# Attention contexts normalised in the row work, one store per set, stacks loaded whole, values one score later

## The chip, the cores and the metric

One core of one Trainium2 chip runs the whole program. The metric is the device time of one execution in microseconds. Engines: TensorE (PE, PEld for its weight loads), VectorE (DVE), ScalarE (ACT), GpSimd (POOL) and SyncE (SP, which only issues DMAs here).

## What is computed

Two transformer layers on 1024 tokens of width 512, all in float32. Layer 0: attention, then a router mix. Layer 1: attention, then a mixture of 16 experts plus a shared one. Each attention has 32 query heads of 16 and 8 key/value heads and, for these sizes, a causal mask:

```python
scores = jnp.einsum('bqhd,bkhd->bhqk', q, k) * SM_SCALE
scores = jnp.where(mask[None, None], scores, jnp.finfo(scores.dtype).min)
probs = jax.nn.softmax(scores, axis=-1)
ctx = jnp.einsum('bhqk,bkhd->bqhd', probs, v).reshape(B, S, HIDDEN)
out = jnp.einsum('bsh,oh->bso', ctx, w_dense) + b_dense
```

Around each part stand layer norms and residual sums.

## The kernel before

`first_phase` norms the input, projects layer 0's q, k and v and rotates q and k. Each result is split into three bf16 parts (`pieces`), which SyncE stores to DRAM (L209 to L213): per quarter of the tokens three stores of 128 KB for each of two q chunks (`q_part`) and three of 64 KB for k (`k_part`).

`core_phase` (from L557) runs both attentions. Its unit is a *set*: one key/value head with its 4 query heads, for tokens 0 to 511 (kind 0), 512 to 767 (kind 1) or 768 to 1023 (kind 2); 8 heads, 3 kinds and 2 layers make 48 sets. A set has 12, 12 or 16 *scores*, in packs of 4. For each score TensorE makes 512 columns or fewer of transposed scores (`score`, L1366), ScalarE takes the exponential into `pt` (L944), GpSimd zeroes the masked part of a diagonal pack (`causal`, L839), and TensorE multiplies the pack by the values (`values`, L1386) into `psO`. v has a 17th column of ones, so row 16 of each 32-row strip of `psO` holds the sum of the exponentials. The maxima that the exponentials need are computed two sets ahead: TensorE `unit` (L1338, L1341), VectorE `unit_max` (L1103), GpSimd `split_maxima`, a turn on TensorE (L1394), ScalarE `take_rows` (L952), and SyncE `rows`, which puts them into rows 96 to 98 of the stack (L704).

The operand `stack` holds 96 rows, products of the bf16 parts, for one set in each of 4 slots. `load(X)` (L677) fills it from DRAM with 9 DMAs for kind 0 and 6 for the others, most with a broadcast.

The division by the row sum goes a long way round. ScalarE copies `psO` to `ob` (`take_output`, L959) at score 5 of the next set. SyncE gathers row 16 of each strip (`take_den`, L710, at score 7), VectorE inverts it (`invert`, L1117, at score 11), SyncE stores it to DRAM (`put_rden`, L715, at score 11), loads it back broadcast to 32 rows for each of 4 heads (`take_inv`, L721, at score 2 of the set after), GpSimd multiplies (`divide`, L863, at score 5), and SyncE stores the four heads' contexts (`put_ctx`, L730, at score 9).

The *row work* is the rest of each layer for a block of 128 tokens, cut into hops (`D_HOPS`, `F_HOPS`, `P_HOPS`, `M_HOPS`, L509 to L515). `SECTIONS` starts the blocks, `SPAN` gives each section a range of scores, and `slot_places` lays one slot of a section after each score that has no value step. Every engine runs its own hops of the slot after its score work, in its instruction order. The D hops begin with `attended` on SyncE (L739: load `ctx_raw`, after all stores of those tokens), `d_high` on ScalarE (L980), `d_low` on VectorE (L1125), `d_project` on TensorE (L1412, L1427), `d_copy` on ScalarE (L988), then statistics, `rstd_of` on GpSimd (L112 to L118) and the apply on ScalarE (L972). `m_turn` is a transpose (L1418), `f_mix` a product (L1453), `m_scatter` four indirect DMAs by GpSimd (L895). TensorE's two spare PSUM banks A and B are passed on in the order of `IN_TURN`; `opened` waits until the use before is given back.

Section 5 (blocks 6 and 7 of layer 1) runs after the last set. `moe_phase` then runs the experts.

All orders are written out by hand: an engine's instructions run strictly in order, and a wait holds everything behind it.

## Time and profile before

| | us |
|---|---|
| Three runs | 1355.95, 1358.19, 1357.52; median 1357.52 |
| The profiled execution | 1351.41 |
| Its span, first to last instruction | 1349.7 |
| TensorE busy | 1046.1 (78%) |
| VectorE busy | 802.2 (59%) |
| ScalarE busy | 657.1 (49%) |
| GpSimd busy | 451.5 (33%) |
| Mean granted TensorE clock | 0.893 of full speed |

Durations and positions below are from the one profiled execution, counted from its first instruction. A matmul's duration includes its pipeline, so several overlap. In a row of the timeline the brackets give the engine's idle time before it and what ended that.

### The profile page before, as it was taken

The numbers are of one execution on the slowest core, as the hardware profiler recorded it, in microseconds if no ns is written. First come the engines' busy times: TensorE is split into PE (matmuls) and PEld (weight loads), VectorE is DVE, ScalarE is ACT, GpSimd is POOL, SyncE is SP. The second block draws the span as 40 slices with busy tenths as digits, with TensorE's granted clock in tenths as the row PEclk, the third lists the DMA queues.
The fourth block names the chain that finished last, engine by engine and source line by source line (L and its number), as shares of the span: only waits on it lengthen the run. The fifth ranks groups of instructions, "written<-read, shape, count | busy, mean of one in ns | idle before, by whom it ended". The sixth has DMA issues, their size and how long they took to land. (4 is left out here: it accounts for less than half of the span.)

```text
span 1349.7 us, 24270 instructions
## 1 busy us (share of the span) xinstructions
PE 1046.1 (78%) x8262; PEld 717.6 (53%) x8262; DVE 802.2 (59%) x1768; ACT 657.1 (49%) x1278; POOL 451.5 (33%) x774
## 2 busy tenths in 40 slices
PE   0957778789899999788988787963289999898930
PEld 0954444345546556344645344432189888798820
DVE  2657566477787676477767555721336555565536
ACT  2323556365565564355555335651036556565611
POOL 2342344332233233234423231241211444444423
PEclk9988999799999999798999768986589999999975
DMA  5123223311213112322232322111145767767554
GB/s 181 52 82 99 77 76 92 92 45 39 67 34 96 43 43 59 92 58 55 65 93 58 34 30 50 35 25 32 65 178 159 243 220 231 241 224 237 176 183 144
DMA packets 109556, 138.57 MB, mean 103 GB/s; under 512 B 41799, under 2 KB 75079, under 8 KB 106000
## 3 DMA queue, kind: packets, MB, share of 16 engines
q1 hardware_dynamic: 100112, 115.22, 29.4%
q0 software_dynamic: 9344, 22.07, 5.3%
q8 instruction: 56, 0.92, 0.3%
q14 instruction: 44, 0.36, 0.1%
HBM read 111.48 MB, written 30.31 MB: 105 GB/s over the span
## 5 line engine op out<-in xcount | busy, mean ns | idle before, releaser
L1103 DVE TENSOR_REDUCE b_mraw<-b_psU 128x1 f32<-128x512 f32 (+2 forms) x728 | 379.1, 551 | 197.7 <-PE b_psU L1341 109.0
L944 ACT ACTIVATE b_pt<-b_psE 128x512 f32<-128x512 f32 (+2 forms) x604 | 323.3, 558 | 291.2 <-PE b_psE L1366 287.9
L1338 PE MATMUL b_psU<-b_stack 96*128 96x512 bf16 (+2 forms) x728 | 251.0, 351 | 27.9 <-DVE b_mraw L1103 13.6
L1366 PE MATMUL b_psE<-b_stack 99*128 99x256 bf16 (+1 forms) x1208 | 228.0, 277 | 42.6 <-ACT b_pt L944 34.5
L1386 PE MATMUL b_psO<-b_pt,v 128*32 128x256 f32 (+3 forms) x2304 | 168.8, 408 | 31.6 <-POOL b_pt L839 27.5
L1366 PEld LDWEIGHTS b_psE<-b_stack 99*128 99x128 bf16 x1208 | 94.9, 103 | 136.1 <-ACT b_pt L944 72.0
L1338 PEld LDWEIGHTS b_psU<-b_stack 96*128 96x128 bf16 x728 | 73.7, 101 | 128.5 <-DVE b_mraw L1103 63.7
L1938 PE MATMUL m_psG<-m_x_hi,m_gu_hi 128*128 128x256 f32 x480 | 140.3, 292 | 0.6 <-DVE m_z L1868 0.6
L1938 PE MATMUL m_psG<-m_x_lo,m_gu_hi 128*128 128x256 f32 x480 | 137.6, 287 | 0.0
L1938 PE MATMUL m_psG<-m_x_hi,m_gu_lo 128*128 128x256 f32 x480 | 137.5, 287 | 0.0
L863 POOL TENSOR_TENSOR b_ob<-b_ob,b_inv 128x256 f32<-128x256 f32 (+1 forms) x48 | 43.5, 907 | 229.3 <-DMA b_inv<-rden_scratch 229.2
L1732 POOL DMA_INDIRECT m_xg<-rows_scratch,m_ids x52 | 60.9, 1171 | 176.7 <-DMA m_ids<-slots_scratch 117.9
L839 POOL TENSOR_SCALAR_AFFINE_SELECT b_pt<-b_pt 128x1024 f32<-128x1024 f32 (+1 forms) x80 | 73.8, 922 | 114.1 <-ACT b_pt L944 113.9
L1341 PE MATMUL b_psU<-mask,identb 128*128 128x128 bf16 x472 | 107.9, 231 | 0.0
L1386 PEld LDWEIGHTS b_psO<-b_pt,v 128*32 128x32 f32 x2304 | 59.4, 113 | 84.1 <-issue 45.4
L1938 PEld LDWEIGHTS m_psG<-m_x_hi,m_gu_hi 128*128 128x128 f32 x480 | 93.4, 194 | 0.9 <-issue 0.8
L1938 PEld LDWEIGHTS m_psG<-m_x_lo,m_gu_hi 128*128 128x128 f32 x480 | 93.2, 194 | 0.0
L1938 PEld LDWEIGHTS m_psG<-m_x_hi,m_gu_lo 128*128 128x128 f32 x480 | 93.1, 194 | 0.0
L1860 DVE TENSOR_TENSOR m_x_lo<-m_psX,m_x_hi 128x1024 fp32r<-128x1024 f32 x30 | 36.8, 1225 | 80.5 <-ACT m_x_hi L1766 80.5
L1753 ACT CAST m_gu_hi<-m_raw_gu 128x512 fp32r<-128x512 f32 x108 | 58.9, 621 | 23.5 <-DMA m_raw_gu<-in_gu 23.5
L1723 POOL DMA_INDIRECT ys_scratch<-m_ysb,m_ids_out x52 | 59.1, 1137 | 29.8 <-issue 14.6
L1799 DVE TENSOR_TENSOR m_gu_lo<-m_raw_gu,m_gu_hi 128x512 fp32r<-128x512 f32 x108 | 67.4, 685 | 0.0
(260 smaller groups left out, 1944.5 us busy)
## 6 DMA issues: line engine op xcount, KB each, us to landing
m_raw_gu<-in_gu SPq DMA_DIRECT2D x27, 1024.0 KB, 5.0
m_raw_dn<-in_dn SPq DMA_DIRECT2D x27, 512.0 KB, 4.6
b_stack<-q_parts_scratch SPq DMA_DIRECT2D x64, 96.0 KB, 2.7
b_stack<-q_parts_scratch SPq DMA_DIRECT2D x64, 64.0 KB, 2.3
b_inv<-rden_scratch SPq DMA_DIRECT2D x64, 64.0 KB
c_ctx_raw<-ctx_scratch SPq DMA_DIRECT2D x16, 256.0 KB, 3.3
b_inv<-rden_scratch SPq DMA_DIRECT2D x128, 32.0 KB
q_parts_scratch<-a_piece SPq DMA_DIRECT2D x24, 128.0 KB, 2.0
```

What stands on the lines that cost most here:

```text
L839: nc.gpsimd.affine_select(out=spot, in_=spot, compare_op=ALU.is_ge, fill=0.0, base=0, pattern=rows + [[1, P]], channel_multiplier=-1).then ...
L944: nc.scalar.activation(pt[at % P_BUFS][:, j, 0:width], psE[E_BANK[E_AT["score", k]]][:, 0:width], ACT.Exp, scale=SCALES[X // (KINDS * NKV) ...
L1103: nc.vector.tensor_reduce(raw, psU[U_BANK[u]][:, 0:nk], AX.X, ALU.max).then_inc(s_max, 1)
L1338: last = nc.tensor.matmul(out[:, 0:nk], stack[0:STACK, slot, q0:q0 + P], stack[0:STACK, slot, k_at:k_at + nk], start=True, stop=not diagonal)
L1341: last = nc.tensor.matmul(out[:, nk - P:nk], identb[:], mask[:], start=False, stop=True)
L1366: last = nc.tensor.matmul(psE[E_BANK[E_AT["score", k]]][:, col:col + to - q0], stack[rows, slot, k_at:k_at + P], stack[rows, slot, q_at:q_ ...
L1386: last = nc.tensor.matmul(psO[32 * j:32 * j + 32, q0:q0 + w], v_of[layer, kb // 4][:, kb % 4, g, :], pt[at % P_BUFS][:, j, col:col + w], s ...
L1723: nc.gpsimd.indirect_dma_start(io["ys"], bass.IndirectOffsetOnAxis(ap=ids_out[n][:, c, 1:2], axis=0), ysb[n][:, c, :], None, bounds_check= ...
L1732: nc.gpsimd.indirect_dma_start(xg[par][:, c, :], None, io["rows"], bass.IndirectOffsetOnAxis(ap=ids[par][:, c, 0:1], axis=0)).then_inc(s_x ...
L1753: nc.scalar.copy(gu_hi[n][:, c, :], raw_gu[n][:, c, :]).then_inc(s_guhi, 1)
L1799: nc.vector.tensor_tensor(gu_lo[n][:, c, :], raw_gu[n][:, c, :], gu_hi[n][:, c, :].bitcast(F32), ALU.subtract).then_inc(s_gulo, 1)
L1938: last = nc.tensor.matmul(psG[:, m, :], wt[:, k, m * P:(m + 1) * P], a[:, k, :], start=(k == 0 and j == 0), stop=(k == KC - 1 and j == 2))
```

## The change

Contexts go to DRAM undivided: a whole `ob` of 128 rows, sums included, in one DMA which ScalarE issues right behind the output copy. `ctx` becomes 32 rows per head (16 contexts, the sum in row 16, the rest unused). In the row work `attended` loads the 32 sums of the block (`den`) and the contexts in four pieces. Three new D hops follow: VectorE inverts `den` (`d_invert`), TensorE spreads the inverses over the 16 rows of each head by a product with 0/1 matrices (`d_spread`, four products of 32 by 128 by 128 in fp32, in bank A), VectorE multiplies `ctx_raw` by them (`d_norm`). `d_high` waits for that.

The parts of q and k are stored once per block of the stack that needs them (6 blocks, so 6 stores where there were 3), and a set's stack is then loaded with 3 DMAs (kind 0) or 2.

`VALUES_AT` and `OUTPUT_AT` move by one score, except for the last value step of kind 0. Sections 0, 3 and 4 start 8, 6 and 8 scores earlier, and the later sections of layer 1 space their blocks by 9 slots, not 7. The stores of normed rows count on two semaphores by parity.

```diff
-STACK_DMAS = from_zero([3 * PARTS if kind_of(x) == 0 else 2 * PARTS for x in range(SETS)])
+STACK_DMAS = from_zero([3 if kind_of(x) == 0 else 2 for x in range(SETS)])
-VALUES_AT = ((3, 7, 11), (3, 6, 10), (3, 6, 10, 14))
-OUTPUT_AT = 5
+VALUES_AT = ((4, 8, 11), (4, 7, 11), (4, 7, 11, 15))
+OUTPUT_AT = 6
-D_HOPS = ["d_high", "d_low", "d_project", "d_project1", ...
+D_HOPS = ["d_invert", "d_spread", "d_norm", "d_high", "d_low", "d_project", "d_project1", ...
-            Plan((0, 9), FIRST_HOPS, range(6, 8)), Plan((0, 7, 14, 21), LATER_HOPS, range(0, 4)),
-            Plan((0, 7), LATER_HOPS, range(4, 6)), Plan((0, 7), LATER_HOPS, range(6, 8))]
-SPAN = [(SCORE0[9] + 12, SCORE0[20] + 8), (SCORE0[20] + 10, SCORE0[27]), (SCORE0[27] + 2, SCORE0[35] + 8),
-        (SCORE0[35] + 10, SCORE0[41] + 8), (SCORE0[41] + 12, SCORE0[48] - 2)]
+            Plan((0, 9), FIRST_HOPS, range(6, 8)), Plan((0, 9, 18, 27), LATER_HOPS, range(0, 4)),
+            Plan((0, 9), LATER_HOPS, range(4, 6)), Plan((0, 7), LATER_HOPS, range(6, 8))]
+SPAN = [(SCORE0[9] + 4, SCORE0[20] + 8), (SCORE0[20] + 10, SCORE0[27]), (SCORE0[27] + 2, SCORE0[35] + 8),
+        (SCORE0[35] + 4, SCORE0[41] + 8), (SCORE0[41] + 4, SCORE0[48] - 2)]
...
+Q_BLOCKS, K_BLOCKS = ((0, 1, 2), (3, 4), (5,)), ((0, 3, 5), (1, 4), (2,))
...
-                        sp.dma_start(q_part(io, 0, part, m // 3, m % 3), piece[:]).then_inc(s_keep[m % 3], 16)
+                        for n in Q_BLOCKS[part]:
+                            sp.dma_start(q_block(io, 0, n, m // 3, m % 3), piece[:]).then_inc(s_keep[m % 3], 16)
...
-                row = 0
-                for part in range(PARTS):
-                    copies = PARTS - part
...
+                q_rows = io[f"q_stack{layer}"][:, g // 4].rearrange("q b f (d h) t -> (b f d) q h t", h=2 * NKV)
+                for n, quarter in enumerate(quarters):
+                    sp.dma_start(stack[0:STACK, slot, n * REP * QUART:(n + 1) * REP * QUART],
+                                 q_rows[:, quarter, h0:h0 + REP, :].rearrange("r h t -> r (h t)")).then_inc(s_stack[slot], 16)
+                k_rows = io[f"k_stack{layer}"].rearrange("b (r g) t -> (b r) g t", g=NKV)
+                sp.dma_start(stack[0:STACK, slot, K_AT:K_AT + n_keys], k_rows[:, g, 0:n_keys]).then_inc(s_stack[slot], 16)
...
-            def take_den(X):
-            def put_rden(X):
-            def take_inv(X):
-            def put_ctx(X):
-            def divide(X):
-            def invert(X):
...
-                sp.dma_start(ctx_raw[i % 2][:], io[f"ctx{layer}"].rearrange("(k p) t -> p k t", p=P)[:, :, i * P:(i + 1) * P]
-                             ).then_inc(s_ctx[i % 2], 16)
+                heads = io[f"ctx{layer}"].rearrange("(h r) t -> h r t", h=NH)[:, :, i * P:(i + 1) * P]
+                sp.dma_start(den[i % 2][:], heads[:, HD, :]).then_inc(s_ctx[i % 2], 16)
+                for k in range(KC):
+                    sp.dma_start(ctx_raw[i % 2][:, k, :], heads[NH // KC * k:NH // KC * (k + 1), 0:HD, :]
+                                 ).then_inc(s_ctx[i % 2], 16)
...
+            def put(X):
+                layer, c, g = X // (KINDS * NKV), kind_of(X), X % NKV
+                act.wait_ge(s_ob, X + 1)
+                nc.scalar.dma_start(io[f"ctx{layer}"][P * g:P * (g + 1), QUERIES[c][0] * P:QUERIES[c][1] * P],
+                             ob[X % 2][:, 0:queries(X)]).then_inc(s_out[X % 2], 16)
...
                     if X >= 1 and s == OUTPUT_AT:
                         take_output(X - 1)
+                        put(X - 1)
...
+            def d_invert(layer, i):
+                n = NB * layer + i
+                dve.wait_ge(s_ctx[i % 2], 16 * (KC + 1) * (n // 2 + 1))
+                if n >= 1:
+                    dve.wait_ge(s_spread, n)
+                nc.vector.reciprocal(rden[:], den[i % 2][:]).then_inc(s_rden, 1)
+
+            def d_norm(layer, i):
+                dve.wait_ge(s_spread, NB * layer + i + 1)
+                nc.vector.tensor_tensor(ctx_raw[i % 2][:].rearrange("p k t -> p (k t)"),
+                                        ctx_raw[i % 2][:].rearrange("p k t -> p (k t)"), regions["A"],
+                                        ALU.mult).then_inc(s_norm, 1)
...
+            def d_spread(layer, i):
+                pe.wait_ge(s_rden, NB * layer + i + 1)
+                out = opened(layer, "d_spread", i)
+                for k in range(KC):
+                    last = nc.tensor.matmul(out[:, k * P:(k + 1) * P], strip[:, k, :], rden[:], start=True, stop=True)
+                last.then_inc(s_spread, 1)
...
-        io[f"ctx{layer}"] = nc.dram_tensor(f"ctx{layer}_scratch", [QW, S], F32).ap()
-        io[f"q_parts{layer}"] = nc.dram_tensor(f"q_parts{layer}_scratch", [PARTS, 4, 2, 2, P, QUART], BF16).ap()
-        io[f"k_parts{layer}"] = nc.dram_tensor(f"k_parts{layer}_scratch", [PARTS, P, S], BF16).ap()
-    io["rden"] = nc.dram_tensor("rden_scratch", [2, REP, S // 2], F32).ap()
+        io[f"ctx{layer}"] = nc.dram_tensor(f"ctx{layer}_scratch", [NH * 32, S], F32).ap()
+        io[f"q_stack{layer}"] = nc.dram_tensor(f"q_stack{layer}_scratch", [4, 2, BLOCKS, 2, P, QUART], BF16).ap()
+        io[f"k_stack{layer}"] = nc.dram_tensor(f"k_stack{layer}_scratch", [BLOCKS, P, S], BF16).ap()
```

## Rows read from the trace of the kernel before

**Rows 1.** Windows by stage: us from:to, length, busy by engine (instructions), PEclk, DMA, GB/s.
```profile
94.20:119.40 25.20, 11.23 (x70) 5.69 (x71) 13.62 (x34) 0.26 (x1) 6.15 (x19) 0.70 0.37 100
119.40:907.60 788.20, 670.92 (x5677) 375.56 (x5675) 515.38 (x1245) 430.63 (x899) 264.64 (x544) 0.92 0.24 60
```

**Rows 2.** TensorE's waits in the attention stage: us in total, times, longest us.
```profile
PE b_psE L1366 <- ACT b_pt L944: 34.5, 70, 8.8
PE b_psO L1386 <- POOL b_pt L839: 27.5, 13, 3.9
...
PE b_psR L1418 <- ACT c_yf L972: 10.2, 5, 4.7
```

**Rows 3.** Waits of GpSimd and of ScalarE in the attention stage.
```profile
POOL b_ob L863 <- DMA b_inv<-rden_scratch: 213.9, 42, 12.0
...
ACT c_ctx_hi L980 <- DMA c_ctx_raw<-ctx_scratch: 21.3, 3, 8.7
```

**Rows 4.** Timeline in set 2: start us, us, engine, line [idle before <-releaser].
```profile
148.77 1.26 POOL L863 TENSOR_TENSOR b_ob<-b_ob,b_inv 128x512 f32<-128x512 f32 x1 [6.17 <-DMA b_inv<-rden_scratch]
...
151.23 1.12 PE L1386 MATMUL b_psO<-b_pt,v 128*32 128x128 f32 x16 [3.90 <-POOL b_pt L839]
```

**Rows 5.** Timeline in set 39, in the row work of the second layer.
```profile
755.67 0.72 POOL L863 TENSOR_TENSOR b_ob<-b_ob,b_inv 128x256 f32<-128x256 f32 x1 [12.03 <-DMA b_inv<-rden_scratch]
...
758.66 1.11 PE L1418 MATMUL b_psR<-ident,c_yf 128*128 128x128 f32 x4 [4.74 <-ACT c_yf L972]
```

**Rows 6.** Windows of sets 1; 2-5; 10-11; 15-26; 27; 31; 39-41. PE, PEld, DVE, ACT, POOL.
```profile
130.20:139.80 9.60, 8.66 (x93) 5.00 (x91) 7.34 (x20) 6.87 (x16) 4.87 (x11) 1.00 0.29 77
139.80:192.90 53.10, 39.16 (x356) 22.47 (x354) 30.43 (x74) 26.66 (x59) 21.74 (x43) 0.91 0.30 79
...
236.60:278.90 42.30, 32.89 (x227) 16.57 (x226) 20.32 (x46) 18.93 (x37) 14.31 (x26) 0.84 0.28 75
...
321.30:543.40 222.10, 205.67 (x1790) 125.58 (x1789) 160.03 (x345) 127.75 (x265) 68.76 (x154) 0.98 0.22 58
543.40:570.20 26.80, 17.59 (x105) 8.74 (x106) 8.84 (x22) 7.72 (x16) 5.48 (x14) 0.68 0.28 74
...
612.60:629.40 16.80, 15.02 (x88) 6.51 (x87) 11.63 (x31) 8.23 (x18) 6.84 (x12) 0.70 0.18 46
...
733.30:815.70 82.40, 59.02 (x400) 31.28 (x401) 46.27 (x154) 29.88 (x63) 27.48 (x47) 0.72 0.32 44
```

**Rows 7.** Timeline of SyncE's queue in set 27.
```profile
551.52 0.93 SPq L747 DMA_DIRECT2D c_ctx_raw<-ctx_scratch  x2
```

**Rows 8.** Groups by line in the stage: shapes xcount | busy us, mean ns | idle before.
```profile
L1453 PE MATMUL b_psR<-c_eb,c_wT 64*128 64x512 f32 x16 | 9.9, 703 | 0.0
...
L1178 DVE SCALAR_TENSOR_TENSOR c_o<-c_yf,c_wsum,b_psR 128x512 f32<-128x512 f32 x8 | 5.9, 742 | 2.7 <-PE b_psR L1453 2.7
```

**Rows 9.** One line: f_mix of one block: durations min/median/max, first and last start.
```profile
L1453 PE MATMUL b_psR<-c_eb,c_wT x2: 589/641/693, 386.2 to 386.8; 64*128 64x512 f32 x2
```

**Rows 10.** Timeline from the last keeps of the first phase to the first score.
```profile
86.47 3.92 SPq L211 DMA_DIRECT2D q_parts_scratch<-a_piece  x6
90.43 1.45 SPq L213 DMA_DIRECT2D k_parts_scratch<-a_piece  x3
...
116.10 0.89 SPq L704 DMA_DIRECT2D b_stack<-b_mT  x1
...
118.79 0.59 PE L1366 MATMUL b_psE<-b_stack 99*128 99x256 bf16 x2 [5.51 <-DMA b_stack<-b_mT]
```

**Rows 11.** Timeline from the last output copy to the first cast of contexts behind it.
```profile
907.17 0.37 ACT L959 COPY b_ob<-b_psO 128x256 f32<-128x256 f32 x1 [4.47 <-PE b_psO L1386]
...
928.09 0.62 ACT L980 CAST c_ctx_hi<-c_ctx_raw 128x512 fp32r<-128x512 f32 x1 [20.55 <-DMA c_ctx_raw<-ctx_scratch]
```

**Rows 12.** DMA issues: out<-in, queue xcount, KB each, median us from issue to landing.
```profile
c_ctx_raw<-ctx_scratch SPq DMA_DIRECT2D x16, 256.0 KB, 3.3
...
ctx_scratch<-b_ob SPq DMA_DIRECT2D x64, 32.0 KB, 1.7
```

More of the change, by code:

```diff
@@ L136, with q_block, k_block @@
           "p_vb", "r_hi", "r_lo", "r_mid", "r_end"]
-def q_part(io, layer, part, quarter, u):
-    return io[f"q_parts{layer}"][part, quarter, u].rearrange("f p t -> p f t")
-def k_part(io, layer, part, quarter):
-    return io[f"k_parts{layer}"][part, :, quarter * QUART:(quarter + 1) * QUART]
+def q_block(io, layer, part, quarter, u):
+    return io[f"q_stack{layer}"][quarter, u, part].rearrange("f p t -> p f t")
+Q_BLOCKS, K_BLOCKS = ((0, 1, 2), (3, 4), (5,)), ((0, 3, 5), (1, 4), (2,))
+BLOCKS = 6
+def k_block(io, layer, part, quarter):
+    return io[f"k_stack{layer}"][part, :, quarter * QUART:(quarter + 1) * QUART]
 def first_phase(nc, name, const, v_of, io):
@@ L507 @@
 E_BANK, E_SINCE = ring(len(IN_E), EARLY_E, 1, E_BUFS)
-D_HOPS = ["d_high", "d_low", "d_project", "d_project1", "d_project2", "d_project3", "d_copy", "d_stats", "d_rstd", "d_w", "d_apply", "d_add",
+D_HOPS = ["d_invert", "d_spread", "d_norm", "d_high", "d_low", "d_project", "d_project1", "d_project2", "d_project3", "d_copy", "d_stats", "d_rstd", "d_w", "d_apply", "d_add",
           "d_next"]
@@ L537 @@
 SLOTS_AFTER = slot_places()
-REGION = {"d_project": "A", "f_mix": "A", "p_va": "A", "f_turn": "B", "f_logits": "B", "f_turn_w": "B", "a_turn": "B",
+REGION = {"d_spread": "A", "d_project": "A", "f_mix": "A", "p_va": "A", "f_turn": "B", "f_logits": "B", "f_turn_w": "B", "a_turn": "B",
           "p_q0a": "B", "p_q1a": "B", "p_ka": "B", "m_turn": "B", "m_logits": "B", "m_count": "B"}
@@ L571, in core_phase @@
         ob = [b.sb(f"ob{n}", [P, 512]) for n in range(2)]
-        inv = b.sb("inv", [P, 512])
-        den, rden = b.sb("den", [P, HD]), b.sb("rden", [P, HD])
         psU = [b.ps(f"psU{n}", [P, 512]) for n in range(U_BUFS)]
@@ L603, in core_phase @@
         ctx_raw = [r.sb(f"ctx_raw{n}", [P, KC, P]) for n in range(2)]
+        den = [r.sb(f"den{n}", [NH, P]) for n in range(2)]
+        rden, strip = r.sb("rden", [NH, P]), r.sb("strip", [NH, KC, P])
         ctx_hi, ctx_lo = ([r.sb(f"{name}{n}", [P, KC, P], F32R) for n in range(2)] for name in ("ctx_hi", "ctx_lo"))
         s_ctx = [sem(f"s_ctx{n}") for n in range(2)]
-        s_ctx_hi, s_ctx_lo, s_proj, s_copied = map(sem, ("s_ctx_hi", "s_ctx_lo", "s_proj", "s_copied"))
+        s_rden, s_spread, s_norm, s_ctx_hi, s_ctx_lo, s_proj, s_copied = map(
+            sem, ("s_rden", "s_spread", "s_norm", "s_ctx_hi", "s_ctx_lo", "s_proj", "s_copied"))
         yd, ya, o0 = (r.sb(n, [P, H]) for n in ("yd", "ya", "o0"))
@@ L705, in rows @@
                              ).then_inc(s_mrow, 16)
-            def take_den(X):
-                sp.wait_ge(s_ob, X + 1)
-                wide = queries(X) // 32
-                sp.dma_start(den[:, 0:wide], ob[X % 2][HD:P:32, 0:queries(X)]).then_inc(s_den, 16)
-            def put_rden(X):
-                sp.wait_ge(s_rden, X + 1)
-                wide = queries(X) // 32
-                sp.dma_start(io["rden"][X % 2, :, 0:queries(X)].rearrange("h (a t) -> h a t", t=wide), rden[:, 0:wide]
-                             ).then_inc(s_rden_out, 16)
-            def take_inv(X):
-                sp.wait_ge(s_rden_out, 16 * (X + 1))
-                for j in range(REP):
-                    sp.dma_start(inv[32 * j:32 * j + 32, 0:queries(X)],
-                                 io["rden"][X % 2, j:j + 1, 0:queries(X)].to_broadcast([32, queries(X)])).then_inc(s_inv, 16)
-            def put_ctx(X):
-                layer, c, g = X // (KINDS * NKV), kind_of(X), X % NKV
-                sp.wait_ge(s_on, X + 1)
-                at = slice(QUERIES[c][0] * P, QUERIES[c][1] * P)
-                for j in range(REP):
-                    h = REP * g + j
-                    sp.dma_start(io[f"ctx{layer}"][h * HD:(h + 1) * HD, at], ob[X % 2][32 * j:32 * j + HD, 0:queries(X)]
-                                 ).then_inc(s_out[X % 2], 16)
             def weights(n):
@@ L769, in keep @@
                     if u < 2:
-                        sp.dma_start(q_part(io, 1, part, quarter, u), piece[:]).then_inc(s_keep[m % 2], 16)
-                    else:
-                        sp.dma_start(k_part(io, 1, part, quarter), piece[:, 0, :]).then_inc(s_keep[m % 2], 16)
+                        for n in Q_BLOCKS[part]:
+                            sp.dma_start(q_block(io, 1, n, quarter, u), piece[:]).then_inc(s_keep[m % 2], 16)
+                    else:
+                        for n in K_BLOCKS[part]:
+                            sp.dma_start(k_block(io, 1, n, quarter), piece[:, 0, :]).then_inc(s_keep[m % 2], 16)
             def normalised(i):
                 sp.wait_ge(norms["m"]["s_out"], i + 1)
-                sp.dma_start(io["rows"][i * P:(i + 1) * P, :], yf[i % 2][:]).then_inc(s_rows, 16)
+                sp.dma_start(io["rows"][i * P:(i + 1) * P, :], yf[i % 2][:]).then_inc(s_rows[i % 2], 16)
             parts = [dict(d_project=lambda i: attended_next(0, i), p_va=turn_table_next, p_kr=lambda i: keep(i, 0),
@@ L824, in _ @@
                 SECTIONS[LAST].step(slot, parts[1])
-            sp.wait_ge(s_rows, 16 * NB)
+            for n in range(2):
+                sp.wait_ge(s_rows[n], 16 * NB // 2)
         @block.gpsimd
@@ L1091, in _ @@
             take_output(SETS - 1)
+            put(SETS - 1)
             for slot in range(SECTIONS[LAST].slots):
```

81 lines of the change are left out of this document (23 added, 58 removed).

## The prediction

> **What bounds the kernel now.** I read the table of stretches first. After a first phase of 94 us come 25 us in which the row loads and the first maxima run [rows 1], then the attention stage, 788 us: 48 sets of 12 or 16 scores, with the row work of both layers put between them. The expert phase behind it is not touched. In the attention stage TensorE is busy 671 of 788 us, VectorE 515, ScalarE 431, GpSimd 265, at a granted clock of 0.92. So TensorE's own in-order stream sets the pace, and a microsecond counts if it is a TensorE idle, TensorE work, or time at the lower of its two clock levels (1.2 of 2.4 GHz).
>
> The waits of that stage come second [rows 2]: TensorE waits 27.5 us for the causal select on GpSimd (L839), 34.5 us for exponentials, 10.2 us for the normalised row block. Those are symptoms. GpSimd waits 213.9 us, in 42 pieces up to 12.0 us, for b_inv, the reciprocals that came back through DRAM; ScalarE waits 21.3 us in three pieces for ctx_raw [rows 3]. The timeline shows how the first becomes a TensorE idle: in set 2 GpSimd stands 6.17 us before the division, its select runs only then, and TensorE idles 3.90 us [rows 4]. In the second layer the division waits 12.03 us, the rstd queued behind it is late, and the transpose waits 4.74 us for yf [rows 5].
>
> The table of sets prices this [rows 6]. Set 1, which has no such wait, takes 9.6 us; sets 2 to 5 take 53.1 us. Sets 15 to 26 (321 to 543 us), full of row work, run at TensorE 206 of 222 us and clock 0.98: full-clock work is 0.91 of the time. Sets 39 to 41 (733 to 816 us) take 82.4 us with 59.0 busy at clock 0.72: only 0.52.
>
> **Parts, one by one.** Negative is faster.
>
> *Division off GpSimd, and the den / rden / inv chain off SyncE.* 48 divisions, reciprocals, den loads, rden stores and 192 inv loads go. What they blocked comes free:
> - Sets 2 to 5 fall to 9.6 us each: 53.1 - 38.4 = 14.7; with set 7, 16. In the first kind of set the value step that waited (the 128-column one, s = 11) is not moved by the new positions, so this gain is the division's alone. Bounds 8 to 20. -16.
> - Sets 39 to 41: 59.0 x 0.72 = 42.5 us of full-clock work; at 0.91 that needs 47 us, 35 less. The wait for b_inv goes, and attended(1, 4) no longer needs a store made two sets later, but the hops of the row work stay (statistics, rstd, apply, one engine after another) and the clock need not come back at once. I take two thirds. Bounds 8 to 35. -24.
> - Sets 10 and 11: 32.9 x 0.84 = 27.6, at 0.91 30.4 of the 42.3 us, 12 less, two thirds: -8.
> - The other sets at a low clock and small waits: -6, bounds 0 to -20.
>
> *Set 27.* There SyncE's ctx_raw loads were issued only at 551.5 us [rows 7], 8 us into the set, behind the old store (4), rden (1), keep (6) and load(30) (9). Now keep issues 12 and the load 3, and ctx_raw 0 itself is 5 with its sums: 20 issues for 21. At about 0.5 us each the contexts land no earlier. The waiting instruction is now d_invert, on VectorE, with maxima queued behind it instead of exponentials. So most of this 26.8 us set stays: -2, bounds -9 to +4. The three other section starts now issue their loads several scores after the store, and cost nothing here.
>
> *d_spread on TensorE, new.* Four fp32 products of 32 rows by 128 columns per block, 14 blocks inside the stage. The nearest row is f_mix (L1453), one fp32 product with 512 columns in two passes, mean 0.703 us [rows 8]; but the two overlap, starting 0.5 to 0.6 us apart [rows 9], so the same 512 columns take 1.1 us. It lies on the bound engine: 14 x 1.1 = 15; some falls into waits: +14. Bounds 5 to 30 (at half clock 2.2 each). The product on VectorE (0.74 us as L1178, [rows 8]) 14 times against 48 reciprocals removed, and VectorE has 270 us idle: 0. If a late d_norm delays d_high, TensorE's d_project waits; that is inside the two-thirds above.
>
> *One store per set from ScalarE.* ScalarE waits for its own copy, then issues 128 rows of 2 or 1 KB. No ScalarE issue is in the trace; SyncE's of 128 rows takes 1.45 / 3 = 0.48 us [rows 10]. Queued behind it are the exponentials, but at this place TensorE has a score and a value step of over 1 us ahead of it, and ScalarE is idle 358 of 788 us. Bounds 0 to 48 x 1 us; I take +3, nearest the idle it sits in.
>
> *Stacks in 2 or 3 DMAs, each part kept in 6 blocks.* Bytes loaded are the same, and no TensorE row waits for a stack after the first set; value 0 inside the stage. At its front it shows: the last quarter's keeps become 18 issues for 9. From 86.47, six of 0.47, six, then six of 0.48 end near 95, not 91.9 [rows 10]; barrier +3. But rows(0), issued at 116.10 behind 27 loads and the small ones, with the first score 118.79 waiting for it, then stands behind 9 loads; it is limited by its maxima (first unit +1.4). First score near 114.6: -4. Bounds -8 to +3.
>
> *Values one score later.* This helps the waits counted above in kinds 1 and 2; nothing more: 0, bounds -5 to +5.
>
> *The end.* After the output copy at 907.17 the path of inverses, divisions and stores takes until the cast at 928.09: 20.9 us [rows 11]. New: copy 0.4, issue 0.5, landing 1.7 (the old store's), five issues 2.4, landing 2.3 (between 1.7 and the 3.3 of ctx_raw [rows 12]), reciprocal 0.3, spread at half clock 2.2, product 0.7: 10.5, so -10.4. Block 7's spread and product now stand between the copy of block 6 and its projection, +2.4. Sum -8, bounds -11 to -4.
> The Trainium skill ("DMA: Bandwidth & Descriptors", "Why a DMA increments its semaphore by 16 and not by 1") says that a copy is spread over the largest number of engines up to 16 that divides both slowest dimensions. The ctx pieces start with 8 heads, so by it they use 8 of 16 engines and land later: the end would gain about 1 us less. No row here shows such a transfer.
>
> **Sum.** Stage: -16 - 24 - 8 - 6 - 2 + 14 + 3 = -39. With -4 and -8: -51. Against the profiled execution (1351.4 us) 1300.4 us; the median of the three runs, 1357.5, lies 6.1 above it, and I carry that along: **1306 us**.
>
> **Rivals.**
> *A. The clock comes back everywhere.* All of the stage runs as sets 15 to 26 do: 671 x 0.92 = 617, plus 15 of spread, over 0.91 is 695 for 788: -93, with the ends -105, 1252 us. For it: the low-clock stretches lie near the long idles. Against: set 31 ran at clock 0.70 with TensorE busy 15.0 of 16.8 us [rows 6], so idles alone don't explain it. The Trainium skill ("TensorE: Matmul & The Clock Gate", "HAM oscillation — how this bites in real kernels") says that waits between bursts throttle the clock again and again, and that removing them keeps it high; that rule would give this case, and set 31 speaks against its being all. Chance 0.14 (below 1275).
> *B. Another wait takes the division's place in the row work.* The hops and d_invert's wait for its five DMAs hold sets 10, 11, 27 and 39 to 41 nearly where they are. Left: 16, the ends 12, 8 in sets 39 to 41, 3 elsewhere, minus 17 for spread and store: -22, 1335 us. Chance 0.20 (above 1325).
> *C. Slower: ScalarE's store is exposed.* If every put holds the exponentials so that TensorE waits 2 us (own copy 0.4 [rows 11] and an issue of 1.6, well over twice the 3.92 / 6 = 0.65 of SyncE's slower ones [rows 10]), 48 x 2 = 96 instead of 3: -51 + 93 = +42, 1399 us. It decides from 54 / 48, about 1.1 us per set. Against: the value step lies just there. Chance 0.03.
> *D. Little net.* B with twice the price for spread (half clock) and a late barrier: near zero. Chance 0.03, of which 0.02 within 0.2%.
> Forecast, 1275 to 1325: 0.60.
>
> About 0.2% (2.7 us) is what a measurement can tell from no change. Faster 0.95, same 0.02, slower 0.03. For 8 in 10 the range takes the forecast, the upper part of A and most of B: 1264 to 1340.
>
> **What would show it.** In the new profile GpSimd has no wait for a DMA of the stage, sets 2 to 5 take under 10.5 us, TensorE's wait for L839 is under 5 us, sets 39 to 41 sum to 50 to 65 us, set 27 is still over 20 us with a VectorE wait for ctx_raw or den, spread shows about 1.1 us per block at full clock, the first score starts near 114.6 us, and from the last output copy to the first cast of ctx_hi it is 10 to 12 us. I am wrong if sets 39 to 41 stay above 75 us (B), if clock in the stage reaches 0.98 (A), or if exponentials idle behind the store with TensorE waiting (C).

## The result, and the profile after

The changed kernel takes 1297.5 us (median of four runs, 1294.4 to 1300.1) against 1357.9 for the kernel before beside it: ratio 0.954, 95% interval 0.948 to 0.960. A control later (c_after below) gave 0.956 (0.952 to 0.960). The profiled execution took 1300.09 us, with a span of 1298.4.

Windows of the new trace: the stage; sets 2 to 5; 9; 10 and 11; 12 to 14; 27; 39 to 41; 46 and 47. Columns as in [rows 1].

```profile
116.00:868.30 752.30, 678.22 (x5789) 387.64 (x5787) 528.53 (x1228) 427.24 (x899) 226.09 (x503) 0.92 0.23 62
...
134.20:170.10 35.90, 34.74 (x357) 20.05 (x355) 27.94 (x69) 25.87 (x59) 15.66 (x34) 1.00 0.31 98
197.50:219.20 21.70, 18.73 (x112) 8.63 (x110) 11.40 (x21) 7.81 (x16) 6.52 (x14) 0.68 0.31 89
219.20:251.20 32.00, 30.06 (x239) 17.55 (x237) 21.35 (x45) 19.45 (x40) 10.45 (x19) 0.90 0.21 65
251.20:304.90 53.70, 46.30 (x345) 23.96 (x346) 38.38 (x88) 26.36 (x56) 13.26 (x38) 0.84 0.12 38
...
530.00:552.70 22.70, 16.32 (x108) 8.88 (x109) 10.11 (x22) 7.08 (x16) 4.57 (x13) 0.77 0.31 90
709.20:770.40 61.20, 52.19 (x403) 27.86 (x401) 43.08 (x138) 29.75 (x62) 21.84 (x39) 0.83 0.50 46
832.90:868.30 35.40, 30.73 (x223) 13.58 (x221) 5.98 (x39) 19.03 (x39) 11.04 (x15) 0.61 0.06 17
```

The stage fell from 788.2 to 752.3 us. Sets 2 to 5 now run without a hole at full clock, 35.9 us for 53.1 [rows 6]; sets 39 to 41 fell from 82.4 to 61.2. But set 9 and sets 12 to 14 are new slow places (11.6 and 42.4 us before), and the clock of the stage is still 0.92.

By groups of sets, each from its first exponential to the next group's (the last group to its last exponential, 3 to 5 us before the stage ends), the stage changed like this:

| sets | before | after | difference |
|---|---|---|---|
| 0 to 8 | 105.5 | 81.5 | -24.0 |
| 9 to 20 | 218.4 | 232.4 | +14.0 |
| 21 to 26 | 100.1 | 100.1 | 0 |
| 27, 28 | 40.5 | 36.8 | -3.7 |
| 29 to 38 | 149.3 | 142.4 | -6.9 |
| 39 to 41 | 82.5 | 61.2 | -21.3 |
| 42 to 47 | 87.0 | 94.8 | +7.8 |

The waits of the stage, where [rows 2, 3] had 27.5 us of TensorE behind the select and 213.9 of GpSimd behind `b_inv`:

```profile
DVE c_rden L1090 <- DMA c_ctx_raw<-ctx_scratch: 19.2, 4, 7.0
...
PE b_psR L1399 <- DVE c_rden L1090: 14.0, 3, 6.0
PE b_psU L1311 <- DVE b_mraw L1073: 13.7, 18, 2.1
PE b_psE L1339 <- ACT b_pt L906: 11.0, 38, 0.9
```

The waits for the select and for `b_inv` are gone. In their place VectorE waits 19.2 us at the reciprocal of `d_invert` (L1090), and TensorE at `d_spread` (L1399) behind it, at the starts of sections: sets 9, 20 and 27. The timeline in set 20, in which SyncE issues the context loads:

```profile
416.21 0.34 SPq L727 DMA_DIRECT2D c_den<-ctx_scratch  x1
416.59 2.56 SPq L729 DMA_DIRECT2D c_ctx_raw<-ctx_scratch  x4
...
421.16 0.94 DVE L1090 RECIPROCAL c_rden<-c_den 32x128 f32<-32x128 f32 x1 [6.24 <-DMA c_ctx_raw<-ctx_scratch]
...
422.15 2.07 PE L1399 MATMUL b_psR<-c_rden,c_strip 32*128 32x128 f32 x8 [5.96 <-DVE c_rden L1090]
```

Five issues, 2.9 us together, and a landing of some 2 stand between the section's start and the reciprocal, and the maxima of the scores are queued behind it. Set 20 took 26.2 us where it had taken 19.0.

The end, after the last output copy, where [rows 11] had 20.9 us to the first cast:

```profile
867.92 0.37 ACT L921 COPY b_ob<-b_psO 128x256 f32<-128x256 f32 x1 [2.63 <-PE b_psO L1359]
868.32 0.33 ACTq L940 DMA_DIRECT2D ctx_scratch<-b_ob  x1
...
870.51 2.55 SPq L729 DMA_DIRECT2D c_ctx_raw<-ctx_scratch  x4
...
874.83 0.94 DVE L1090 RECIPROCAL c_rden<-c_den 32x128 f32<-32x128 f32 x1 [16.97 <-DMA c_ctx_raw<-ctx_scratch]
...
878.66 0.62 ACT L948 CAST c_ctx_hi<-c_ctx_raw 128x512 fp32r<-128x512 f32 x1 [10.37 <-DVE c_ctx_raw L1094]
```

Now it is 10.7 us. From the output copy to the expert phase's first load of weights it is 57.6 us (867.92 to 925.54) where it was 64.9 (907.17 to 972.09).

### The profile page after: what moved, and what is told of

Its sections match the earlier page's. It is cut to its first block and busy times, and to the rows that moved or that the text cites. A ratio compares the mean times of both kernels' runs of the same rounds, so it can differ in the third digit from the quotient of the medians.

```text
span 1298.4 us, 23952 instructions
## 1 busy us (share of the span) xinstructions
PE 1057.4 (81%) x8390; PEld 733.8 (57%) x8390; DVE 817.6 (63%) x1752; ACT 653.5 (50%) x1278; POOL 412.0 (32%) x726
## 5 line engine op out<-in xcount | busy, mean ns | idle before, releaser
L1073 DVE TENSOR_REDUCE b_mraw<-b_psU 128x1 f32<-128x512 f32 (+2 forms) x728 | 375.0, 550 | 146.5 <-PE b_psU L1314 100.0
L906 ACT ACTIVATE b_pt<-b_psE 128x512 f32<-128x512 f32 (+2 forms) x604 | 317.6, 556 | 293.7 <-PE b_psE L1339 279.4
L1311 PE MATMUL b_psU<-b_stack 96*128 96x512 bf16 (+2 forms) x728 | 244.8, 348 | 30.1 <-DMA b_stack<-k_stack_scratch 14.7
L1339 PE MATMUL b_psE<-b_stack 99*128 99x256 bf16 (+1 forms) x1208 | 226.4, 280 | 13.9 <-ACT b_pt L906 11.0
L1359 PE MATMUL b_psO<-b_pt,v 128*32 128x256 f32 (+3 forms) x2304 | 171.9, 414 | 3.8 <-ACT b_ob L921 2.6
L1311 PEld LDWEIGHTS b_psU<-b_stack 96*128 96x128 bf16 x728 | 72.1, 101 | 123.8 <-DVE b_mraw L1073 64.8
L1734 ACT CAST m_gu_hi<-m_raw_gu 128x512 fp32r<-128x512 f32 x108 | 58.9, 621 | 23.5 <-DMA m_raw_gu<-in_gu 23.5
L1704 POOL DMA_INDIRECT ys_scratch<-m_ysb,m_ids_out x52 | 59.6, 1146 | 29.7 <-issue 14.3
L1314 PEld LDWEIGHTS b_psU<-mask,identb 128*128 128x128 bf16 x472 | 48.7, 103 | 6.0 <-issue 0.3
```

Source lines behind the costliest of these rows:

```text
L906: nc.scalar.activation(pt[at % P_BUFS][:, j, 0:width], psE[E_BANK[E_AT["score", k]]][:, 0:width], ACT.Exp, scale=SCALES[X // (KINDS * NKV) ...
L1073: nc.vector.tensor_reduce(raw, psU[U_BANK[u]][:, 0:nk], AX.X, ALU.max).then_inc(s_max, 1)
L1311: last = nc.tensor.matmul(out[:, 0:nk], stack[0:STACK, slot, q0:q0 + P], stack[0:STACK, slot, k_at:k_at + nk], start=True, stop=not diagonal)
L1314: last = nc.tensor.matmul(out[:, nk - P:nk], identb[:], mask[:], start=False, stop=True)
L1339: last = nc.tensor.matmul(psE[E_BANK[E_AT["score", k]]][:, col:col + to - q0], stack[rows, slot, k_at:k_at + P], stack[rows, slot, q_at:q_ ...
L1359: last = nc.tensor.matmul(psO[32 * j:32 * j + 32, q0:q0 + w], v_of[layer, kb // 4][:, kb % 4, g, :], pt[at % P_BUFS][:, j, col:col + w], s ...
```

## The experiments

Each was timed in five rounds beside the kernel before. They ran in three batches, the first eight kernels on one chip. There the kernel before took 1358.2 us in the first batch and 1343.6 in the second, and 1361.0 in the third, on another chip. So ratios of different batches can be compared to about one per cent, and those of one batch closer. Windows are from one profiled execution of each kernel. Two executions of the changed kernel (the one above and the control) differ by 10.1 us in sets 39 to 41 and by 6.4 in sets 42 to 47, so small differences in these two groups say little.

### First batch: the parts one by one

**b1_no_wait**, the kernel before with a division that waits for nothing that went through DRAM. It multiplies by ones, so it leaves out the normalisation; all its transfers and issues stay.

```diff
-                sp.dma_start(inv[32 * j:32 * j + 32, 0:queries(X)],
+                sp.dma_start(inv_off[32 * j:32 * j + 32, 0:queries(X)],
...
-                pool.wait_ge(s_inv, 16 * REP * (X + 1))
+                pool.wait_ge(s_den, 16 * (X + 1))
...
+            nc.gpsimd.memset(inv[:], 1.0).then_inc(s_ones, 1)
```

> The kernel before, in which GpSimd's division multiplies by a tile of ones and so waits for nothing that went through DRAM; the den, rden and inv transfers, the reciprocals and the 48 multiplications all stay. It leaves out the normalisation of the contexts, so other rows of experts may be chosen and the expert phase may differ: it is read from the attention stage. Theory (the division's wait on GpSimd is the main cost of before, 54 us in all by the prediction's terms -16, -24, -8, -6): stage from 788 to about 735 to 745 us, sets 2 to 5 from 53.1 to 38 to 40 us, total near 1308, ratio 0.964. Rival (the wait is a symptom, and what the change gained came from the moved values, the whole stacks and the removed issues of SyncE): stage above 775, sets 2 to 5 above 48.

Measured 1341.0 us, ratio 0.988 (0.983 to 0.993): 16 us and not 50. Stage 770.1 us, sets 2 to 5 47.1 (6.0 less), sets 39 to 41 68.4 (14.1 less): neither theory. The timeline of SyncE's queue in set 3 shows what holds sets 2 to 5 now:

```profile
151.04 1.25 SPq L695 DMA_DIRECT2D b_stack<-q_parts_scratch  x2
152.33 0.59 SPq L698 DMA_DIRECT2D b_stack<-k_parts_scratch  x1
152.97 1.23 SPq L695 DMA_DIRECT2D b_stack<-q_parts_scratch  x2
154.24 0.59 SPq L698 DMA_DIRECT2D b_stack<-k_parts_scratch  x1
154.87 1.04 SPq L695 DMA_DIRECT2D b_stack<-q_parts_scratch  x2
155.96 0.43 SPq L698 DMA_DIRECT2D b_stack<-k_parts_scratch  x1
156.51 1.74 SPq L723 DMA_DIRECT2D b_inv_off<-rden_scratch  x4
158.29 0.83 SPq L704 DMA_DIRECT2D b_stack<-b_mT  x1
159.16 0.42 SPq L739 DMA_DIRECT2D c_w_raw<-in_wd  x1
159.63 0.64 SPq L710 DMA_DIRECT2D b_den<-b_ob  x1
160.32 3.23 SPq L732 DMA_DIRECT2D ctx_scratch<-b_ob  x4
163.59 0.42 SPq L715 DMA_DIRECT2D rden_scratch<-b_rden  x1
```

At most 0.12 us separate one issue from the next. The row durations from 151.04 to 163.59 sum to 12.0 of 12.5 us; over sets 2 to 5 they sum to 43 of 47.1: 20 us for loads of the stacks' parts, 20 for the division's chain (den, rden, inv and the four context stores of each set), the rest for `rows` and weights. In the kernel before the same sums are 22 and 19, in all 44 of 53.1. A set that TensorE could do in 9.6 us needs over 10 us of issues: SyncE is a second bound right behind the division. And TensorE, which waited for no stack in these sets before, does so now (its waits there: us in total, times, longest):

```profile
PE b_psU L1342 <- DMA b_stack<-k_parts_scratch: 2.8, 2, 1.7
```

**e1_values_back**, the changed kernel with the values and the output copy one score earlier again:

```diff
-VALUES_AT = ((4, 8, 11), (4, 7, 11), (4, 7, 11, 15))
-OUTPUT_AT = 6
+VALUES_AT = ((3, 7, 11), (3, 6, 10), (3, 6, 10, 14))
+OUTPUT_AT = 5
```

> The changed kernel with the values and the output copy at their former scores. Theory (the moved values are worth nothing by themselves): within 3 us of the changed kernel's 1297.5, ratio to the kernel before 0.953 to 0.958. Rival (they carry part of sets 2 to 5 or feed the late waits for the select): slower than the changed kernel by 8 us or more, ratio 0.962 or above, with sets 2 to 5 above 40 us.

Measured 1328.5 us, ratio 0.977 (0.972 to 0.983). The theory fell: the moved values are worth 2.1 to 2.4% here, about 30 us. The rival's size is met (8 us or more), but of its places only the select: sets 2 to 5 take 36.8 us, only 0.9 more. The loss is spread: against the control (c_after, below) 2.3 us in sets 0 to 8, 4.5 in 9 to 11, 10.2 in 21 to 26, 2.6 in 27 and 28, 4.2 in 29 to 38, 6.7 from 39 on, and 5.9 less in 12 to 20. TensorE's waits in the stage:

```profile
PE b_psE L1339 <- ACT b_pt L906: 24.1, 64, 6.1
PE b_psU L1311 <- DVE b_mraw L1073: 23.7, 21, 7.5
...
PE b_psO L1359 <- POOL b_pt L810: 6.6, 7, 1.9
```

The exponentials and maxima, 11.0 and 13.7 us above, are late twice as long, and the select is waited for again. The positions of the values also set which scores carry a slot of row work, so it isn't settled whether the extra score of slack or the other places of the row work make the difference.

**e2_store_sp**: `put` is moved from ScalarE, behind `take_output`, to SyncE at `OUTPUT_AT + 2`.

```diff
-                        put(X - 1)
...
+                    if X >= 1 and s == OUTPUT_AT + 2:
+                        put(X - 1)
```

> The changed kernel with the one store per set issued by SyncE two scores behind the output copy instead of by ScalarE. Theory (ScalarE's issue of 0.33 us lies in its idle time): within 3 us of 1297.5, ratio 0.953 to 0.958. Rival (the issue behind the copy holds the exponentials): faster by 48 x 0.33 = 16 us, 1282, ratio 0.944, and TensorE's wait for exponentials falls by as much. Second rival (SyncE's stores would stand behind its other waits, late): slower by over 5 us.

Measured 1292.8 us, ratio 0.954 (0.950 to 0.958), that of the changed kernel. The store costs ScalarE nothing that shows in the ratio: the theory holds, though the median lies 4.7 us below 1297.5 where it allowed 3. The 16 us of the rival (ratio 0.944) are excluded. The profiled stage took 740.7 us, 11.6 less than the changed kernel's; whether anything of that is the store's isn't settled.

**e3_parts**: `q_part`, `k_part`, their three stores per chunk and the loads in 9 or 6 DMAs put back into the changed kernel.

```diff
-STACK_DMAS = from_zero([3 if kind_of(x) == 0 else 2 for x in range(SETS)])
+STACK_DMAS = from_zero([3 * PARTS if kind_of(x) == 0 else 2 * PARTS for x in range(SETS)])
```

> The changed kernel with each part stored once and the stacks loaded in 9 or 6 DMAs, as before. Theory (whole stacks show only ahead of the stage, where the first score came 3.4 us sooner): 1301, ratio 0.956 to 0.960, first score near 119.5 us, stage within 3 us of 752. Rival (SyncE's 6 more issues per set at 0.43 us delay the context loads of the row work): stage 760 us or more, with longer waits of VectorE for ctx_raw, ratio 0.965.

Measured 1304.2 us, ratio 0.962 (0.958 to 0.966); first score at 119.8 us, stage 748.7. Its window of sets 2 to 5:

```profile
138.00:173.90 35.90, 34.74 (x358) 20.09 (x356) 27.96 (x69) 25.89 (x58) 15.87 (x34) 1.00 0.35 98
```

With nine loads per set these sets are as short as in the changed kernel. SyncE issues for 23.5 of the 35.9 us: with the division's chain gone, the nine loads fit into its time. The front shows them, 3.8 us; the ratio is 0.6 to 0.8% above that of the changed kernel, 8 to 11 us, slightly more than the theory allowed, and where the rest of that lies isn't located. In a kernel that keeps the chain the same loads do bound, as b2_no_wait_whole shows.

### Second batch: the spread and the section starts

**e4_spread_twice**: `for k in 2 * list(range(KC))` in `d_spread`.

> The changed kernel with the four products of the spread done twice per block (same results), 14 blocks inside the attention stage and 2 behind it. Theory (TensorE's stream is the bound, so 1.1 us more per block at full clock and up to 2.1 at half): slower by 15 to 25 us, 1312 to 1322, ratio 0.967 to 0.974. Rival (spread falls mostly into waits): slower by 5 us or less, ratio at most 0.960.

Measured 1309.9 us, ratio 0.973 (0.969 to 0.977). TensorE's busy time of the spread in the stage rose from 18.6 to 33.0 us. By the ratios the doubling costs 1.7 to 1.9%, some 24 us; by the stages it costs 3 to 5 us (757.1 for 752.3 and, in the control, 754.2). With the drift of the kernel before between the batches this bounds the term between 3 and 25 us and settles no size within that.

**e8_den_own**: the sums are counted on `s_dens`; the reciprocal waits for that alone and `d_norm` for the four pieces.

```diff
-                dve.wait_ge(s_ctx[i % 2], 16 * (KC + 1) * (n // 2 + 1))
+                dve.wait_ge(s_dens[i % 2], 16 * (n // 2 + 1))
...
                 dve.wait_ge(s_spread, NB * layer + i + 1)
+                dve.wait_ge(s_ctx[i % 2], 16 * KC * ((NB * layer + i) // 2 + 1))
```

> The changed kernel with the sums (den) counted on a semaphore of their own: the reciprocal waits for the 32-row load alone, the normalising product waits for the four context loads. Theory (d_invert's wait for five DMAs, 19.2 us in 4 pieces with the maxima queued behind it, holds the section starts): the waits of sets 9, 20, 27 shrink by 2 us each and a part moves to the product; faster by 3 to 8 us, ratio 0.948 to 0.953. Rival (the wait only moves one hop on, to the product, and TensorE waits for it all the same): within 2 us of 1297.5.

Measured 1281.4 us, ratio 0.9515 (0.948 to 0.955). VectorE's wait at the reciprocal fell from 19.2 to 9.0 us, TensorE's at the spread from 14.0 to 7.7; sets 9, 20 and 27 took 17.9, 21.1 and 20.6 us for 21.7, 26.2 and 22.7. The waits moved as the theory said. The ratio alone would not tell it from the changed kernel; the stage took 733.2 us for 752.3 and, in the control, 754.2.

**e7_loads_early**: the first two blocks' loads six scores ahead of the section.

```diff
-                        if p == start - 2:
+                        if p == start - 6:
```

> The changed kernel with the first two blocks' context loads of each section issued six scores ahead of its start and not two. Theory (the loads of the section starts are late because SyncE issues them with its other work just ahead): the waits of the reciprocal at sets 9, 20, 27 (5.8 us on average) fall to under 2, sets 20 and 27 lose 4 to 6 us each, total 1283 to 1291, ratio 0.944 to 0.951. Rival (the sets are long because of the row work and the lower clock behind, not the wait): faster by under 3 us although the waits go.

Measured 1277.9 us, ratio 0.949 (0.947 to 0.952). Set 20 fell to 17.8 us and set 27 to 15.0, both at full clock, and of VectorE's waits at the reciprocal one of 2.5 us is left. The waits went, and the sets with them; the stage took 731 us. The ratio is 0.5 to 0.7% below that of the changed kernel, within what batches differ by; f_combo repeats the edit beside a control.

**s_034**: three sections start where they did before.

```diff
-SPAN = [(SCORE0[9] + 4, ...
-        (SCORE0[35] + 4, SCORE0[41] + 8), (SCORE0[41] + 4, SCORE0[48] - 2)]
+SPAN = [(SCORE0[9] + 12, ...
+        (SCORE0[35] + 10, SCORE0[41] + 8), (SCORE0[41] + 12, SCORE0[48] - 2)]
```

> The changed kernel with three sections of the row work started at their former places (12, 10 and 12 scores into sets 9, 35 and 41, not 4), their spacing as changed. Theory (the earlier start brings the first loads ahead of the last stores of the sets they need, so that set 9 took 21.7 us; a later start squeezes the row work of a section into fewer scores): set 9 back near 12 us but sets 10 to 20 and 36 to 47 longer, net within 5 us of 1297.5. Rival (the early start is what gained in sets 39 to 41): slower by over 10 us, sets 39 to 41 above 70 us.

Measured 1290.6 us, ratio 0.960 (0.957 to 0.963). Set 9 is back at 11.6 us, sets 12 to 14 at 43.9, and sets 16 and 17 rose from 43.4 to 50.9: sets 9 to 20 take 218.1 us for 232.4. Set 36 rose from 13.9 to 22.6. Sets 10 and 11 took 31.9 and sets 39 to 41 59.9, so the early starts aren't what gained there. The ratio is 0.4 to 0.6% above that of the changed kernel, which two batches can't tell apart; the stage took 738.4 us, shorter than the changed kernel's. The first section is better late, the fourth better early. The spacing of 9 slots in layer 1 was not taken back by itself and stays untried.

### Third batch: SyncE, the values alone, a control and the best of it

**b2_no_wait_whole** is b1_no_wait with the blocks and whole stacks of the change.

> The kernel before with the division that waits for nothing (as in b1_no_wait; the normalisation of the contexts is left out) and in addition the stacks kept in 6 blocks and loaded in 3 or 2 DMAs. In b1_no_wait sets 2 to 5 still took 47.1 us, with SyncE issuing for 43 of them without a gap and TensorE waiting 2.8 us for stacks. Theory (SyncE's own issues are the second limit there): the 9 loads of a set took 6.1 us of SyncE and 3 of 0.43 take 1.3, so sets 2 to 5 fall to 37 to 40 us, and the stage by 10 to 18 us, ratio to the kernel before 0.972 to 0.980. Rival (GpSimd's multiplication of 1.27 us holds the select, and SyncE costs nothing): sets 2 to 5 stay above 45 us, ratio 0.985 or above.

Measured 1322.6 us, ratio 0.972 (0.968 to 0.977). SyncE's queue in set 3, and then the window of sets 2 to 5:

```profile
144.23 0.90 SPq L696 DMA_DIRECT2D b_stack<-q_stack_scratch  x2
145.18 0.43 SPq L699 DMA_DIRECT2D b_stack<-k_stack_scratch  x1
...
149.75 1.86 SPq L732 DMA_DIRECT2D ctx_scratch<-b_ob  x4
153.06 0.34 SPq L715 DMA_DIRECT2D rden_scratch<-b_rden  x1
```

```profile
134.90:171.80 36.90, 34.42 (x356) 20.04 (x354) 28.38 (x72) 26.32 (x58) 20.85 (x39) 1.00 0.41 111
```

A set's stack now takes SyncE 1.3 us, the queue stands still for 1.4 us ahead of the rden store (151.61 to 153.06), and sets 2 to 5 take 37.0 us, with GpSimd's multiplication of 1.27 us still in place. In these sets the theory holds and the rival falls: taking away the division's wait was worth 6.0 us, and cutting SyncE's nine loads to three another 10.1. The stage, 761.6 us, fell by 8.5 where the theory had 10 to 18; this profiled execution (1335.3 us) was the longest of the six. The kernel before with whole stacks and the division's wait kept was not run, so what the loads are worth alone there stays open.

**b3_values_moved** is the kernel before with the new `VALUES_AT` and `OUTPUT_AT` alone.

> The kernel before with the values and the output copy at the changed kernel's scores, nothing else. Theory (one score, some 0.65 us, more for exponentials and select ahead of a value step, and other places for the row work between, is worth about what it was worth in the changed kernel, where moving them back cost 2.4%): ratio 0.976 to 0.988. Rival (it pays only where the division, SyncE and the section starts are out of the way, since the select of before is late by up to 6 us): ratio 0.995 to 1.005, sets 2 to 5 within 2 us of 53.1.

Measured 1344.5 us, ratio 0.990 (0.985 to 0.995). Between the two: worth 1.0% here (0.5 to 1.5) against 2.1 to 2.4% in the changed kernel. Sets 2 to 5 took 52.4 us. By the ratios the move pays in both kernels, and more once the other waits are gone. The one profile doesn't show where it pays here: the stage took 787.5 us for 788.2, sets 0 to 41 some 7.5 us less and sets 42 to 47 as much more.

**c_after**, the changed kernel as it is:

> The changed kernel itself once more, as the control beside the others on one chip: ratio 0.954, within 0.005, whatever the theory. If it is further off, the ratios of experiments that ran on different chips can't be set against each other below about one per cent.

Measured 1301.6 us, ratio 0.956 (0.952 to 0.960). In its profiled execution sets 39 to 41 took 71.3 us, not 61.2, and sets 42 to 47 88.4, not 94.8. In the other experiments on the changed kernel, e1_values_back apart, sets 39 to 41 took 59.9 to 64.8 us, so 71.3 is the exception.

**f_combo** joins the edits of e7_loads_early and e8_den_own, and starts the first section at `SCORE0[9] + 12`.

> The changed kernel with its first context loads of a section six scores ahead of the start, the sums on a semaphore of their own, and the first section at its former place, 12 scores into set 9. Theory (late context loads at the section starts and the crowded sets 12 to 14 are what is left of the waits that the change made): set 9 near 11.6 us, sets 12 to 14 near 44 us and not 53.7, sets 20 and 27 under 19 and 16 us; stage 715 to 725 us, ratio 0.938 to 0.946, below the changed kernel and the kernel before. Rival (the three overlap, and the row work only moves to sets 16 and 17): no better than the early loads alone, 0.949.

Measured 1274.3 us, ratio 0.937 (0.933 to 0.941), 2.0% below the changed kernel in the same batch. Its windows of the stage, set 9, sets 12 to 14, set 20 and set 27:

```profile
115.20:843.00 727.80, 664.00 (x5789) 380.62 (x5786) 527.00 (x1229) 426.28 (x899) 224.68 (x503) 0.95 0.25 64
...
196.90:208.50 11.60, 9.75 (x99) 4.78 (x98) 7.50 (x18) 7.42 (x15) 4.88 (x10) 1.00 0.40 124
241.90:286.30 44.40, 40.13 (x338) 21.62 (x339) 37.06 (x89) 26.76 (x59) 12.81 (x39) 0.92 0.13 40
392.40:410.10 17.70, 16.23 (x155) 9.63 (x154) 14.39 (x25) 10.87 (x23) 3.57 (x7) 1.00 0.64 188
511.40:526.40 15.00, 13.49 (x108) 7.11 (x108) 10.07 (x22) 6.92 (x15) 4.61 (x13) 1.00 0.46 136
```

All four places came out as expected; the stage, some 3 us over its bound, did not quite. Part of the rival's move is there too: sets 16 and 17 took 51.8 us for 43.2 in the control. Against the control, sets 9 to 20 are 16.5 us shorter and sets 27 and 28 7.7; another 11.0 lie in sets 39 to 41, where the control was the exception, and are not put down to the edits. It is faster than both kernels.

## Why the prediction came out as it did

The total was 8.5 us too high (1306 for 1297.5). Against the profiled executions: 1300.4 forecast, 1300.1 found, made up of -35.9 in the stage (forecast -39), -3.4 at the front, -7.3 at the end and -4.7 in the expert phase, for which nothing was forecast. By the medians 60.4 us went where 51 were forecast. The closeness of the total is in part luck, owed to misses of both signs: the terms for the division were too large together, and the moved values, put at nothing, carried some 30 us (e1).

- **Division off GpSimd, and its chain off SyncE: -16, -24, -8 and -6.** Right in sets 2 to 5, too large in all. The prediction explained these 54 us by the waits of GpSimd and named the chain's issues without a price. The wait alone gave 16 us (b1): 6.0 in sets 2 to 5, and 14.1 of the 24 in sets 39 to 41, where it is most of the 21 found. In sets 2 to 5 the forecast of 38.4 us was met (35.9). "So this gain is the division's alone" holds if the chain on SyncE is counted with the division: with the values alone moved the sets took 52.4 us (b3), and with the division and its chain gone too but nine loads kept 35.9 (e3). What was missing is that SyncE, issuing for 44 of those 53 us, was a second bound, so that removing the wait alone could pay only 6.0 of the 17.2. The changed kernel without the moved values (e1) is 2.3% below the kernel before, some 31 us, where the prediction's sum, with nothing for them, was 51.
- **Stacks in 2 or 3 DMAs: 0 inside the stage.** Held for this change: putting the nine loads back cost nothing in sets 2 to 5 and nothing in the stage (748.7 us for 752.3). The reason given, that no TensorE row waits for a stack, does not carry it: no row did in the kernel before either, and yet the same cut was worth 10.1 us in sets 2 to 5 where the chain stayed (b1 to b2). It is 0 because the chain leaves SyncE at the same time. The front came as said: first score at 116.0 (forecast 114.6), -3.4 for -4.
- **Values one score later: 0.** Failed, outside the bounds of -5 to +5. 1.0% alone in the kernel before, 2.1 to 2.4% taken back from the changed one.
- **Sets 39 to 41: 50 to 65 us.** 61.2 in the first profiled execution, 71.3 in the control. -21 or -11 for -24. What is known of the rest is told in the last section.
- **Sets 10 and 11: -8.** 42.3 to 32.0 us, -10.3; but sets 9 and 12 to 14, which the section now fills eight scores earlier, grew by 10.1 and 11.3. Sets 9 to 20 together are 14.0 slower where the sum had them faster. The prediction priced the sets that had been slow and not the ones that the earlier start would fill; s_034 and f_combo show that it was this start. With the old start sets 9 to 20 took 218.1 us, as long as before (218.4), and sets 10 and 11 were still at 31.9.
- **Section starts.** "The three other section starts now issue their loads several scores after the store, and cost nothing here" failed at set 20 (+7.2) and in part at set 9. The store was done; the five issues and their landing were late by themselves, with VectorE's maxima queued behind the wait. For set 27 the forecast was -2 and a set of over 20 us with VectorE waiting, found as 22.7 us and -4.1.
- **Spread: +14, at 1.1 us per block.** 1.12 us per block at full clock, 2.07 at half, busy 18.6 in all. Its price in time lies between 3 and 25 us by e4.
- **ScalarE's store: +3.** Nothing measurable, at 0.33 us per issue where 0.48 was taken. Rival C fell with it.
- **The end: 10.5 us to the cast, -8.** 10.7 us and -7.3. Terms inside were off: the five issues took 2.9 us and not 2.4, the reciprocal 0.94 and not 0.3, and the contexts landed 1.8 us behind their issue, not 2.3. The 0.3 had no row beside it; the kernel before inverted 128 x 8 or 128 x 16 elements in 0.19 to 0.25 us. At L1090 32 x 128 take 931 ns, 7.3 ns per column, while the product at L1094 does 512 columns in 681 ns, 1.3 each. The Trainium skill ("VectorE: DVE Perf Modes", "Walkthrough: the 8-slice pipeline in each mode") says that VectorE divides iteratively with a repeat count of 8. The trace agrees in that a column of the reciprocal is the slower one, 5.5 times here; it does not show that the repeats are the reason.
- **The Trainium skill's rule on 8 of 16 DMA engines** ("DMA: Bandwidth & Descriptors", "Why a DMA increments its semaphore by 16 and not by 1") would have made the end gain 1 us less. The spread over 8 engines itself can be read from the trace, since that section also says that each engine that takes part ends with a small write to the semaphore. For the two loads of the sums and the eight pieces of contexts behind the last set (870.0 to 878.0 us) the profile counts:

```profile
DMA packets 1184, 0.56 MB, mean 70 GB/s; under 512 B 96, under 2 KB 1184, under 8 KB 1184
```

The 1088 packets of 512 B are the data, 64 for the sums and 128 for each piece. A store of 128 rows has 16 packets of 4 bytes beside its data (867 to 870 us); with 16 for each load of the sums, 8 are left for each piece, as the rule has it. The later landing did not come: 1.8 us where 2.3 was taken. The end gained 0.7 less than forecast, and the reciprocal alone explains 0.6.
- **The clock** (rival A) did not come back: 0.92 in the stage before and after, 0.94 in the control, 0.95 in f_combo. In sets 46 and 47 it was 0.61, and up to their last exponential these grew by 8.3 us in the first profiled execution but only by 1.8 in the control.
- **The expert phase** from its first load of weights took 372.9 us for 377.6, which no step foresaw. In b3_values_moved, with the code of before there, it took 374.6, so part of it is the spread between executions.

Rival B (another wait in the row work takes the division's place) described set 20 and part of the misses in sets 9 to 20 better than the forecast did, while the forecast's total was carried in part by a gain it had set at zero, that of the values.

## What to carry to other kernels

When one wait hides everything, sum the issue time of each DMA queue per tile of work and set it beside the time that the bound engine needs: a queue that issues for 44 of 53 us is the next bound, although nothing waits for it yet. Ask of every part of a change what it takes off that queue. Here the wait alone paid 6.0 us, fewer stack loads behind it 10.1, and with the division's chain gone the same loads cost nothing: such prices can't be worked out one part at a time and added. A wait that is moved to another engine should get its loads early enough for their issues as well as their landing, and each semaphore should cover only what the waiting instruction reads; those two small edits and one start put back gave another 2.0%.
